# Accumulating transfers of four fold tiles each, three a quarter, in a pair-product kernel on one core

**Profiler page.** One profiled execution on the slowest core, in us unless ns is written; L12 is line 12 of the kernel. 1 busy time (PEld: TensorE's weight loads), 2 busy tenths in 40 slices (PEclk: granted clock), 3 DMA queues, 4 the chain that ended last, 5 costly groups with the idle time before them and its releaser, 6 DMA issues.

```text
span 836.4 us, 38665 instructions
## 1 busy us (share of the span) xinstructions
PE 827.2 (99%) x15208; PEld 339.2 (41%) x15208; DVE 789.7 (94%) x699; ACT 781.5 (93%) x5296; POOL 749.4 (90%) x342
## 2 busy tenths in 40 slices
PE   8999999999999999999999999999999999999996
PEld 3333444543334333433344554433333544433332
DVE  7999999999999999999999999999999999999995
ACT  2999999999799999999979999999997999999997
POOL 4998898998999888898899999889999989888995
PEclk9999999999999999999999999999999999999999
DMA  9978659679987765967998887587899788765675
GB/s 348 353 239 251 216 138 304 181 215 368 370 254 235 236 211 166 298 201 205 359 346 233 241 276 205 189 266 215 245 359 313 239 261 252 224 173 214 209 209 156
DMA packets 74342, 208.55 MB, mean 249 GB/s; under 512 B 13360, under 2 KB 13616, under 8 KB 70064
## 3 DMA queue, kind: packets, MB, share of 16 engines
q1 hardware_dynamic: 69264, 172.00, 57.4%
q0 software_dynamic: 4608, 33.56, 20.1%
q10 hardware_dynamic: 288, 0.52, 0.2%
HBM read 126.62 MB, written 45.88 MB: 206 GB/s over the span
## 4 chain that ended last, share of the span: by engine, by line
PE 96%; DMA 1%; SPq 1%; POOL 1%; POOLq 0%; DVE 0%; issue 0%; ACT 0%; DVEq 0%
PE ps L307 62%; PE ps L349 18%; PE ps L319 16%; DMA wT<-w 1%; POOL low L459 1%; POOLq L186 0%; SPq L517 0%; SPq L543 0%; DVE high L398 0%; ACT o_blk L474 0%; SPq L529 0%; DVE low L398 0%; SPq L536 0%; SPq L563 0%; SPq L594 0%
## 5 line engine op out<-in xcount | busy, mean ns | idle before, releaser
L485 ACT ACTIVATE bprod<-bprod 128x64 f32<-128x64 f32 x2560 | 612.9, 246 | 11.9 <-DVE bprod L398 11.9
L307 PE MATMUL ps<-moving,wT 64*32 64x512 f32 x9920 | 586.8, 589 | 1.3 <-DMA wT<-w 0.6
L459 POOL TENSOR_TENSOR low<-low,high 128x1024 f32<-128x1024 f32 x216 | 523.6, 2554 | 28.8 <-DVE high L398 28.2
L485 ACT ACTIVATION_READ_ACCUMULATOR bprod<-bprod 128x1 f32 x2560 | 493.8, 193 | 0.0
L307 PEld LDWEIGHTS ps<-moving,wT 64*32 64x32 f32 x9920 | 223.8, 106 | 314.3 <-issue 212.6
L398 DVE TENSOR_TENSOR low<-ps,mult 128x1024 f32<-128x1024 f32 x216 | 262.9, 1217 | 19.8 <-PE ps L307 19.5
L398 DVE TENSOR_TENSOR high<-ps,mult 128x1024 f32<-128x1024 f32 x216 | 262.6, 1216 | 4.4 <-PE ps L307 4.0
L398 DVE TENSOR_TENSOR bprod<-ps,x_nat 128x1024 f32<-128x1024 f32 x160 | 192.1, 1217 | 12.2 <-PE ps L319 11.7
L319 PE MATMUL ps<-wB,moving 64*32 64x512 f32 x2560 | 175.9, 590 | 0.1
L349 PE MATMUL ps<-low,pick 64*32 64x512 f32 x2208 | 153.6, 590 | 2.6 <-POOL low L459 2.3
L442 POOL TENSOR_TENSOR low<-spill,xo 128x1024 f32<-128x1024 f32 x58 | 145.4, 2519 | 6.3 <-ACT spill L468 6.3
(11 more groups left out here) (12 smaller groups left out, 7.3 us busy)
## 6 DMA issues: line engine op xcount, KB each, us to landing
out<-o_blk SPq DMA_DIRECT2D x85, 512.0 KB, 6.9
wT<-w SPq DMA_DIRECT2D x123, 320.0 KB, 6.9
front<-back POOLq DMA_DIRECT2D x32, 1024.0 KB, 10.1
xo<-xd SPq DMA_DIRECT2D x60, 512.0 KB, 7.3
moving<-xv SPq DMA_DIRECT2D x79, 256.0 KB, 7.2
mult<-xm SPq DMA_DIRECT2D x35, 512.0 KB, 7.6
wB<-wb SPq DMA_DIRECT2D x40, 256.0 KB, 5.6
x_nat<-xn SPq DMA_DIRECT2D x16, 256.0 KB, 9.6
```

Of the source, the lines that this page charges most:

```text
L307: mm = pe.matmul(ps_slot(v)[c:c + 32, u, :], wT[rows, g % WSLOTS, col:col + 32], moving_of(ch, pairs[u])[rows, :], start=True, stop=True)
L459: pool.tensor_tensor(low_of(j), low_of(j), high[:, FOLDS[j] % HIGH, :, :], ALU.add).then_inc(fold_ready, 1)
L485: act.activation(products, products, ACT.Copy, accum_out=b_out[:, n % 2, b, e:e + 1]).then_inc(reduced, 1)
```

**Timings so far.**

| what | value |
|---|---|
| median of 3 runs | 841.07 us (840.66 to 842.92) |
| the profiled execution's own time | 838.24 us |
| its span in the trace | 836.4 us |
| TensorE busy | 827.2 us, 99% |
| VectorE busy | 789.7 us, 94% |
| ScalarE busy | 781.5 us, 93% |
| GpSimd busy | 749.4 us, 90% |
| granted TensorE clock, all slices | 1.0 |
| accumulating queue | 4608 packets, 33.56 MB, 20.1% of 16 engines |
| all DMA | 208.55 MB, mean 249 GB/s |

**Task.**

```python
# inputs: x (2048, 40, 64) f32; param (64, 780, 64) f32; 780 = pairs (i, j) with i < j of 40
p = x[:, rowidx]          # (2048, 780, 64)
q = x[:, colidx]
out = einsum('bie,fie,bif->bi', p, param, q)[:, None, :]   # (2048, 1, 780)
```

**Change tried.** Each accumulating transfer now takes four consecutive fold tiles (2 MB) in place of two (1 MB), and each quarter has three of them in place of eight, so that 12 fold tiles of 70 are sent in place of 16. There is one set of `front` and `back` for four tiles in place of two sets for two. Of a transfer's four tiles the second and the fourth have their second slot spilled; before it was the second of two. The issue has `max_dma_last_dim=8192`. `KINDS` is another string, with the same 70, 40 and 15.

```diff
-SENT = 8
-SETS = 2
+SENT = 3
+PER = 4
+SETS = 1
 SENT_LAG = 16
-SPILLED_PARTS = (1,)
+SPILLED_PARTS = (1, 3)
...
+KINDS = ("FFFbbFbFFFFbobFoFbFFboFbFFFFbFbbFoFFFbFboFbbFFFFFbbFboFFoFbbFbFFF"
+         "FFobbbFFbFFFbobFFbbFoFFFbFFFbFboFFbFFoFbFbbFbFFboFFFbFbFFFoo")
...
-TWOS = [(2 * i + 1) * (len(CHUNK_FOLDS) // 2) // (2 * SENT) for i in range(SENT)]
-SENT_TILES = [ch * NT + CHUNK_FOLDS[2 * t + part] for ch in range(CHUNKS) for t in TWOS for part in range(2)]
+SENT_FROM = [i * len(CHUNK_FOLDS) // SENT + 2 for i in range(SENT)]
+SENT_TILES = [ch * NT + CHUNK_FOLDS[f + part] for ch in range(CHUNKS) for f in SENT_FROM for part in range(PER)]
...
-        front = sb("front", [P, SETS, 2, 2, CH])
-        back = sb("back", [P, SETS, 2, 2, CH])
+        front = sb("front", [P, SETS, PER, 2, CH])
+        back = sb("back", [P, SETS, PER, 2, CH])
...
-                    if SENT_NO[j] % 2:
-                        i = SENT_NO[j] // 2 % SETS
+                    if SENT_NO[j] % PER == PER - 1:
+                        i = SENT_NO[j] // PER % SETS
                         pool.wait_ge(prod_ready, BY_DVE[LAST_SLOT[j] + 1])
                         pool.wait_ge(spill_prod_ready, SPILLS[j + 1])
-                        pool.dma_start(front[:, i, :, :, :], back[:, i, :, :, :], accum_op=ALU.add).then_inc(back_added[i], 16)
+                        pool.dma_start(front[:, i, :, :, :], back[:, i, :, :, :], accum_op=ALU.add,
+                                       max_dma_last_dim=8192).then_inc(back_added[i], 16)
```

More of the change, by code:

```diff
@@ L105 @@
 SPILLED = [j for j, (_, (kind, d, k)) in enumerate(ALL) if kind == "own" and j < len(ALL) - 2
-           or j in SENT_NO and SENT_NO[j] % 2 in SPILLED_PARTS]
+           or j in SENT_NO and SENT_NO[j] % PER in SPILLED_PARTS]
 SPILLED_SLOTS = [LAST_SLOT[j] for j in SPILLED]
@@ L114 @@
 NGH = -(-(VS - len(BATCH_PAIRS) * NB) // GROUP)
-READY = [LAST_SLOT[SENT_TILES[SENT_NO[j] | 1]] + SENT_LAG if j in SENT_NO else LAST_SLOT[j] for j in range(len(ALL))]
+READY = [LAST_SLOT[SENT_TILES[SENT_NO[j] // PER * PER + PER - 1]] + SENT_LAG if j in SENT_NO else LAST_SLOT[j] for j in range(len(ALL))]
 SUMMED = sorted([j for j in range(len(ALL)) if KIND[j] != "batch"], key=lambda j: READY[j])
@@ L259, in low_of @@
             if j in SENT_NO:
-                return front[:, SENT_NO[j] // 2 % SETS, SENT_NO[j] % 2, :, :]
+                return front[:, SENT_NO[j] // PER % SETS, SENT_NO[j] % PER, :, :]
             return low[:, LOW_NO[j] % LOW, :, :]
         def back_of(j):
-            return back[:, SENT_NO[j] // 2 % SETS, SENT_NO[j] % 2, :, :]
+            return back[:, SENT_NO[j] // PER % SETS, SENT_NO[j] % PER, :, :]
         def twice(row):
@@ L271, in sums_before_low @@
             if j in SENT_NO:
-                old = (SENT_NO[j] // 2 - SETS) * 2
-                return PLACE[SENT_TILES[old + 1]] // TILES + 1 if old >= 0 else 0
+                old = (SENT_NO[j] // PER - SETS) * PER
+                return PLACE[SENT_TILES[old + PER - 1]] // TILES + 1 if old >= 0 else 0
             return PLACE[LOW_TILES[LOW_NO[j] - LOW]] // TILES + 1 if LOW_NO[j] >= LOW else 0
@@ L331, in wait_summands @@
                     pe.wait_ge(spill_prod_ready, SPILLS[spilled[-1]] + 1)
-                for n in sorted({SENT_NO[j] // 2 for j in tiles if j in SENT_NO}):
+                for n in sorted({SENT_NO[j] // PER for j in tiles if j in SENT_NO}):
                     pe.wait_ge(back_added[n % SETS], 16 * (n // SETS + 1))
```

**Estimate beforehand.** The prediction took TensorE to bound the kernel, its work unchanged, with hardly 6 us to win. Small gains (issues, traffic) against small losses (VectorE, lumps) summed to near zero, 841.3 us; range 836.5 to 849 us.

**After the run.** About level: a run takes 0.4% more time than it did.

The changed kernel took 844.5 us (median of 5, 842.92 to 845.5) and the kernel before, beside it, 840.66 us. The ratio is 1.004, with a 95% interval of 1.0023 to 1.0058: slower by 0.4%, some 3.8 us, inside the forecast range of 836.5 to 849 us and 3.2 us above its middle figure of 841.3 us. The forecast had held "faster" and "slower" equally likely, 0.30 each, and "same" more likely, 0.40.

A forecast was written before the change was run, and what follows sets the result against it.

The forecast's parts named there:

- faster: Whole kernel: fewer GpSimd interruptions and a better fitting order remove most of 6 us of TensorE delays, giving 836.5 us; chance 0.30.
- slower: Whole kernel: the time comes out above that of before, within a range reaching up to 849 us; chance 0.30.
- same: Whole kernel: small gains and small losses sum to near zero, about 841.3 us; chance 0.40.
- lumps: GpSimd: relief comes in three lumps a quarter, not eight; it falls behind some 2 us, about one of three `high` buffers.
- TensorE bounds the kernel: TensorE: 15208 records need 811 us at the best rate; its work is unchanged, so hardly more than 6 us can be won.
- GpSimd would come out 2 us heavier: GpSimd: sixteen adds more +39 us, eight spilled products fewer -19 us, 20 issues fewer -18 us; about even.
- ScalarE 8 us lighter: ScalarE: it loses eight copies, -8 us.
- VectorE would gain 10 us: VectorE: eight products at 1.22 us, +10 us; from 96 busy of each 100 us to 97, still under TensorE.
- A 2 MB transfer would land within 20 us: Accumulating transfers: twice the 1 MB size takes up to 20 us; its sums come over 20 us after the last slot.
- Less accumulated traffic: DMA: accumulated traffic falls by a quarter, which helps loads a little, though each burst is longer.
- The sum near zero: Whole kernel: small gains (issues, traffic) stand against small losses (VectorE, lumps), giving 841.3 us.

**Why the time came out as it did, and where the prediction failed.**

The change replaced eight 1 MB accumulating transfers a quarter by three of 2 MB, with a new order of the tiles. The kernel became 0.4% slower, 844.5 against 840.7 us.

**The main cause is not the bytes of the transfers but how the compute engines' work now fits together.** With the transfers cut to 256 KB each, the changed kernel took 839.8 us and the kernel before 836.8 us: 3.0 us of the 3.8 us are there without most of the traffic. The remaining 0.8 us lies within the uncertainty of the comparison. What these 3 us look like is read from the two traces with cut transfers, by stretches of 200 us (the number after TensorE's busy time counts its matmul records). The changed kernel:

```profile
core 0: us, PE busy (x) PEld busy (x) DVE busy (x) ACT busy (x) POOL busy (x), PEclk, DMA share, GB/s
...
21.00:221.00 200.00, 199.07 (x3656) 71.44 (x3648) 190.84 (x169) 187.94 (x1295) 182.59 (x80) 1.00 0.64 221
221.00:421.00 200.00, 199.78 (x3693) 71.69 (x3685) 192.65 (x170) 191.05 (x1302) 181.76 (x80) 1.00 0.63 213
421.00:621.00 200.00, 199.92 (x3712) 71.19 (x3704) 194.44 (x172) 187.38 (x1292) 183.41 (x81) 1.00 0.63 212
621.00:821.00 200.00, 200.00 (x3712) 72.35 (x3704) 193.22 (x170) 188.62 (x1288) 184.19 (x81) 1.00 0.59 200
```

The kernel before, with the same cut:

```profile
21.00:221.00 200.00, 199.93 (x3696) 75.75 (x3688) 192.08 (x169) 192.69 (x1312) 182.61 (x83) 1.00 0.69 227
221.00:421.00 200.00, 199.92 (x3712) 73.88 (x3704) 191.78 (x169) 191.49 (x1304) 181.91 (x83) 1.00 0.67 222
421.00:621.00 200.00, 200.00 (x3720) 83.66 (x3711) 192.43 (x169) 190.81 (x1290) 184.84 (x85) 1.00 0.69 226
621.00:821.00 200.00, 200.00 (x3728) 75.96 (x3720) 192.68 (x169) 190.86 (x1304) 183.81 (x84) 1.00 0.60 196
```

TensorE is shown busy nearly throughout in both, but passes 83 records fewer in these 800 us; at 53.3 ns each (1876 records in the best 100 us of before) that is 4.4 us. Against that the changed kernel passed 16 records more in the first 21 us (272 against 256), and its end behind these stretches, each record priced alike, is 0.9 us shorter, which leaves the 2.7 us between the two spans. Half of the loss, 40 records, falls in the first stretch, the rest in small pieces. What the trace offers for the small pieces are waits of the next slot's weight load for a PSUM position that VectorE has not yet emptied. The three largest such rows, in the changed kernel and then in the kernel before, both with cut transfers (in total, times, longest):

```profile
PEld ps L314 <- DVE high L405: 35.5, 101, 0.9
PEld ps L314 <- DVE bprod L405: 24.3, 55, 0.9
PEld ps L314 <- DVE low L405: 24.0, 69, 0.8
```

```profile
PEld ps L307 <- DVE high L398: 28.4, 84, 0.9
PEld ps L307 <- DVE bprod L398: 24.2, 61, 0.9
PEld ps L307 <- DVE low L398: 20.3, 66, 0.9
```

They sum to 83.8 against 72.9 us; all the weight load's waits for VectorE's products sum to 173.5 against 151.5 us. Most of such a wait is hidden behind matmuls still running, so the sum does not price the time: with VectorE relieved it fell from 173.5 to 160.5 us for at most 1.4 us of time, and with VectorE loaded in the kernel before it rose from 151.5 to 165.2 us for 7.3 us or more. That these waits are the small pieces is likely and not shown. In the first stretch one sum also waited 0.6 us for GpSimd's adds. The end of the run is better: the kernel before waits 2.3 us for GpSimd at its last sums, the changed kernel 0.6 us.

**What of it is VectorE's eight more products is bounded, not settled.** Sixteen extra half-length products in the kernel before, with cut transfers, raised it from 836.8 to 844.2 us, so a load of that size can be more than enough. Taking about as much away from the changed kernel gave back only 0 to 1.4 us of the 3.0. A likely reason, not tested, is that the changed kernel's order was written with the eight products in it, while the extra ones were put where the order had no room. The remaining 1.6 to 3 us are left to the order and to the sent tiles that come in lumps, by elimination; no run isolated them. The single set of `front` and `back` shows no cost: no row of the changed kernel's waits has VectorE waiting for it to come free.

**Point by point.**

- TensorE bounds the kernel and its work is unchanged: right, 15208 records in both, granted clock 1.0.
- GpSimd would come out 2 us heavier: the total is right, 774.3 to 776.7 us for the sum of its groups, issues included, but by two misses that cancel. The adds grew by 35 us and not 39, and the issues fell by 14 us and not 18, because one issue of 2 MB cost 1.2 us in place of the assumed 0.9.
- ScalarE 8 us lighter: 774.6 against 781.5 us busy, 6.9 us.
- VectorE would gain 10 us and come to 97 of each 100 us, "still under TensorE": its busy time rose by 6.9 us. Reading a share below TensorE's as free room is the weak step. With VectorE loaded by 10.9 us of extra products in the kernel before, 7.3 to 8.5 us of them went into the time. How much of the changed kernel's own loss comes this way is open: relieving it gave back 0 to 1.4 us.
- The lumps would be tolerable: TensorE's waits for GpSimd at sums were 1.3 us in all, 0.6 us near the start and 0.7 us at the end, against 2.3 us in the kernel before. What the lumps cost otherwise no run isolated.
- A 2 MB transfer would land within 20 us and just fit ahead of its sums: right, 17.0 us, and TensorE waited for it once, 0.4 us.
- Less accumulated traffic "helps loads a little": the weight loads landed after 6.3 us in place of 6.9 and the loads of the multipliers after 6.3 in place of 7.6, but TensorE had hardly waited for loads, and no gain in time is seen. Cutting most of the traffic gained about 5 us in either kernel.
- The sum near zero, 841.3 us: **this is the step that missed**, by 3.2 us. Small losses were set against small gains of the same size (issues, traffic), and the gains did not come: with most of the traffic out of both kernels the changed one was 3.0 us slower. The range held, and it was wide enough for either sign.

**What to carry to other kernels.**

Where two engines stand at 99% and 95% around a ring of a few buffers, do not price an addition to the second at zero: here 7.3 to 8.5 us of 10.9 us went into the time where the order of the work was left as it was. When a suspected cost is taken out of the changed kernel and the time falls, take it out of the kernel before as well: here both fell by 5 us, and the first run alone would have named the wrong cause. Two schedules tuned for two structures can be compared only as pairs; crossing them left the kernel 9 and 13 us above the kernel before and said little of the structures.

**What the runs showed of the hardware.**

- An accumulating transfer within the chip's on-core memory slows the loads and stores while it lasts: in the changed kernel they moved 73 GB/s while its data ran and 234 GB/s in the rest, and loads of 256 to 320 KB that usually land after 6 to 7 us landed after 19 to 22 us at worst, in the kernel with the same tiles in 1 MB transfers.
- Instruction blocks take a share of the same 16 DMA engines, 0.9%. The changed kernel's TensorE stopped for 1.0 and 1.3 us in the middle of a sum and a slot, one during a transfer and one 2 us after it had landed, and the stops vanished with the bytes. That late instruction blocks caused them is not shown. The Trainium skill, Runtime: NRT & Kernel Launch, section "Instruction fetch mechanics", says that each engine fetches its instructions in blocks of 16 KB by a DMA queue of its own; the trace has 120 packets totalling 1.97 MB on that queue, which is 16 KB each.
- Part of the scatter goes with the traffic: with the transfers cut, ten executions of the changed kernel lay within 1.4 us and six of the kernel before within 2.0 us; uncut, five of the changed kernel spread over 2.6 us and seventeen of the kernel before over 4.0 us. Another part goes with the granted clock: of sixteen executions of the kernel before, seven with a mean clock of 0.997 or 0.998 took 842.8 us in the median, and nine with 0.999 or 1.0 took 840.3 us.
- A stop of TensorE can cost more than its length. In the kernel with the same tiles in 1 MB transfers the granted clock fell to 0.50, the 1.2 GHz level, around a stop of 6.5 us and stayed there for some 3 us of work after it. In the kernel before with VectorE loaded, the clock averaged 0.57 from 834 to 838 us, behind a wait of 2.3 us for GpSimd; in the profiled execution of the kernel before it stayed at 1.0 behind the same wait.
- Two issues of 1 MB that follow each other within 5.4 us do not shorten the burst, 2.07 MB in 12 us near the start, and the second costs another issue of 0.9 us.
